# Expert tiles around the last chunk's routing in a decoder layer

## The edit

The routing items become functions that both stages can call. Chunks 0 to 2 are routed inside cross attention as before, and a first table lists 17 tiles that these three chunks are sure to fill. The last chunk's routing items are placed between the first nine tiles of the expert stage, a second table lists the other 22 tiles, and padding is written before tile 17 is loaded. Input buffers go from four to six; two PSUM buffers (`px`, `py`) become single, and two banks (`pr`) serve the routing. TensorE reads its two offsets of a tile before they are used. In the end norm GpSimd adds the two expert rows, VectorE adds the residual and takes statistics, and ScalarE normalizes; the second rows are loaded by ScalarE's queue.

```diff
+FULL = (2 * (T - C) - (E - 1) * P) // P
+REST = TILES - FULL
-XR = 4
+XR = 6
+YR = 4
...
+                    if c >= NC - 2:
+                        route.append(("table", c, 0))
...
+                        final = c == NC - 1
+                        first, amount = (FULL, REST) if final else (0, FULL)
+                        link(nc.vector.tensor_scalar_add(enough[:], counts[:], 0.0 if final else 1.0 - P))
...
-                        sp.wait_ge(s_sent, 16 * 2 * NT)
+                        sp.wait_ge(s_sent, 16 * 2 * TC * (NC - 1))
...
-            px = psum(tail, "px", [P, 2, C])
+            px = psum(tail, "px", [P, C])
+            py = psum(tail, "py", [P, C])
-            py = psum(tail, "py", [P, 2, C])
+            pr = psum(tail, "pr", [P, 2, C])
...
+                                   ((3, 0), "norm", 0), ((4, 0), "x2t", 0), ((4, 0), "x2t", 1), ((5, 0), "logit", 0), ((5, 1), "ltr", 0),
+                                   ((5, 1), "copy", 0), ((6, 1), "gate", 0), ((8, 0), "rank", 0), ((8, 0), "send", 0), ((8, 1), "table", 0)]:
+                side.setdefault(where, []).append((kind, NC - 1, k))
...
                     for i in range(TILES):
+                        if i == FULL:
+                            sp.wait_ge(pads_ready, 2)
+                            sp.dma_start(sent[E * CAP:].rearrange("(b p) d -> p b d", p=P), pads[:, E:]).then_inc(s_out, 16)
+                            sp.wait_ge(tab_ready, 2)
+                            for e in range(E):
+                                row = sp.value_load(pad_at[0:1, e:e + 1], min_val=0, max_val=E * CAP - P)
+                                sp.dma_start(sent[bass.ds(row, P)], pads[:, e]).then_inc(s_out, 16)
+                            sp.wait_ge(s_out, 16 * (E + 1))
+                            sp.wait_ge(s_sent, 16 * 2 * NT)
                         if i >= XR:
-                            sp.wait_ge(s_y[i % XR], 16 * (i // XR))
+                            sp.wait_ge(s_y[(i - XR) % YR], 16 * ((i - XR) // YR + 1))
...
                     turn_in(0)
                     turn_in(1)
-                    hidden(0)
+                    first_layer(0, column_of(0))
                     turn_back(0)
+                    column = column_of(1)
                     for i in range(TILES):
                         if i + 1 < TILES:
-                            hidden(i + 1)
+                            first_layer(i + 1, column)
+                        rows = rows_of(i)
                         if i + 2 < TILES:
+                            column = column_of(i + 2)
                             turn_in(i + 2)
-                        output(i)
+                        side_items(i, 0)
+                        second_layer(i, rows)
+                        side_items(i, 1)
                         if i + 1 < TILES:
                             turn_back(i + 1)
...
+                    for c in range(NC):
+                        act.wait_ge(offset_ready, c + 1)
+                        for n in range(TC * c, TC * (c + 1)):
+                            nc.scalar.activation(x_sb[:, n], x_sb[:, n], ACT.Identity, bias=offset[:, n:n + 1],
+                                                 scale=rstd[:, n:n + 1]).then_inc(normed, 1)
...
-                        dve.wait_ge(rstd_ready, NC + c + 1)
-                        for n in range(TC * c, TC * (c + 1)):
-                            nc.vector.tensor_scalar(x_sb[:, n], x_sb[:, n], mv[:, n, 0:1], rstd[:, n:n + 1],
-                                                    ALU.subtract, ALU.mult).then_inc(normed, 1)
+                        offsets(c)
```

More of the change, by code:

```diff
@@ L79, in psum, with chain @@
         return scope.enter_context(nc.psum_tensor(name, shape, dt))
-    def chain(eng, name):
-        done = Count(sem(name))
+    dve_links = Count(sem("dve_links"))
+    def chain(eng, done):
         def link(ins):
@@ L315, in _ @@
                     def _(dve):
-                        link = chain(dve, "rope_chain")
+                        link = chain(dve, dve_links)
                         dve.wait_ge(s_b, 16 * 5)
@@ L620, in _ @@
                     def _(dve):
-                        link = chain(dve, f"{tag}_dve_chain")
+                        link = chain(dve, dve_links)
                         link(nc.vector.memset(piece_max[:], LOW))
@@ L805, in _ @@
                 def _(dve):
-                    link = chain(dve, f"{tag}_norm_chain")
+                    link = chain(dve, dve_links)
                     def rest_of(c):
@@ L933, in _ @@
                         def _(pool):
-                            link = chain(pool, "rows_chain")
+                            link = chain(pool, Count(sem("rows_chain")))
                             nc.gpsimd.memset(ones_b[:], 1.0).then_inc(set2, 1)
@@ L1056, in _ @@
                         def _(dve):
-                            link = chain(dve, "choose_chain")
+                            link = chain(dve, dve_links)
                             def split(n):
@@ L1154, in decoder_layer @@
             minus_half = sb(tail, "minus_half", [P, TC])
+            rw_sb = [sb(tail, f"rw_{n}", [P, KD, E], F32R) for n in ("first", "rest")]
+            xwc_sb = sb(tail, "xwc_sb", [P, KD, D])
+            iota8 = sb(tail, "iota8", [P, E])
+            tables_sb = sb(tail, "tables_sb", [1, 16 + E * E + TILES + E])
+            places_sb = sb(tail, "places_sb", [P, 2 * NT + SPARE], U32)
+            x2T = [sb(tail, f"x2T_{n}", [P, KD, C], F32R) for n in ("first", "rest")]
+            xd = sb(tail, "xd", [P, 2, TC, ROW])
@@ new lines, in decoder_layer @@
+            gate = sb(tail, "gate", [P, TC, E])
+            top8 = sb(tail, "top8", [P, TC, 8])
+            at8 = sb(tail, "at8", [P, TC, 8], U32)
+            at_f = sb(tail, "at_f", [P, TC, 2])
+            total = sb(tail, "total", [P, TC, 1])
+            hot = sb(tail, "hot", [P, 2, TC, E])
+            hot_b = sb(tail, "hot_b", [P, TC, E], BF16)
+            chosen_b = sb(tail, "chosen_b", [P, 2, E], BF16)
+            in_chunk = sb(tail, "in_chunk", [P, E])
+            rank = sb(tail, "rank", [P, TC, E])
@@ new lines, in decoder_layer @@
+            picked = sb(tail, "picked", [P, 2, TC, E])
+            place_f = sb(tail, "expert_place_f", [P, 2, TC, 1])
+            place = sb(tail, "expert_place", [P, 2, TC, 1], U32)
+            counts = sb(tail, "expert_counts", [1, E])
+            enough = sb(tail, "expert_enough", [1, E])
+            weighed = sb(tail, "weighed", [1, REST * E])
+            tiles_of = sb(tail, "expert_tiles", [1, E, 1])
+            whole_of = sb(tail, "expert_whole", [1, E, 1])
+            ends = sb(tail, "expert_ends", [1, E, 1])
@@ new lines, in decoder_layer @@
+            early = sb(tail, "expert_early", [1, E + 1, 1])
+            jump = sb(tail, "expert_jump", [1, E, 1])
+            passed = sb(tail, "passed", [1, REST, E])
+            over = weighed[:, 0:E * 16].rearrange("o (e m) -> o e m", m=16)
+            spread = weighed[:, 0:E * E].rearrange("o (e f) -> o e f", f=E)
+            found = sb(tail, "found", [1, 3, REST, 1])
+            pad_f = sb(tail, "pad_f", [1, E])
+            oT = o_tok[:, 2 * TC:3 * TC].rearrange("p (k a) d -> p k (a d)", k=KD)
@@ L1170, in decoder_layer @@
                 inverse = sb(stage, "cross_inverse", [P, 2, C // P, GH])
[L1171 to L1203, removed]
                 banks = psum(stage, "banks", [P, 8, C])
@@ new lines, in decoder_layer, with free_of @@
+                made_at, read_by, copied_by = {}, {}, {}
+                for item in route:
+                    if item[0] in ("back", "proj", "x2t", "logit", "ltr", "rank", "table"):
+                        made_at[item] = len(made_at) + 1
+                    if item[0] in ("proj", "x2t", "rank", "table"):
+                        read_by[item] = len(read_by) + 1
+                    if item[0] in ("back", "logit", "ltr"):
+                        copied_by[item] = len(copied_by) + 1
+                def free_of(item):
+                    return (route_read, read_by[item]) if item in read_by else (act_read, copied_by[item])
@@ new lines, in route_pool @@
+                def route_pool(pool, item):
+                    kind, c, _ = item
+                    if kind == "stats":
+                        mine = rstd[:, TC * c:TC * (c + 1)]
+                        pool.wait_ge(var_ready, c + 1)
+                        nc.gpsimd.tensor_tensor(mine, mine, minus_half[:], ALU.pow).then_inc(rstd_ready, 1)
+                    elif kind == "send":
+                        pool.wait_ge(rows_copied, 2 * (c + 1))
+                        pool.wait_ge(gates_ready, c + 1)
+                        pool.wait_ge(place_ready, c + 1)
+                        for q in range(TC):
+                            for k in range(2):
+                                nc.gpsimd.indirect_dma_start(
```

(169 more changed lines are left out.)

431 lines of the change are left out of this document (178 added, 253 removed).

## The program it belongs to

```python
x = layernorm(x + attention(x))
x = layernorm(x + cross_attention(x, ctx))
probs = sigmoid(x @ router_w.T)
topw, sel = top_k(probs, 2)
topw = topw / (topw.sum(-1, keepdims=True) + 1e-20)
h = square(relu(einsum('td,edw->tew', x, W1e)))
y = einsum('tew,ewd->ted', h, W2e)
x = layernorm(x + einsum('ted,te->td', y, combine))   # combine: topw at the chosen experts
```

## The kernel as it stood

| | us |
|---|---|
| median of 3 runs | 1300.15 (1297.92 to 1301.29) |
| the profiled execution's own time | 1311.26 |
| its span | 1309.5 |
| TensorE matmuls busy in the span | 1060.8 |
| VectorE busy | 898.2 |
| ScalarE busy | 579.6 |
| GpSimd busy | 261.3 |

### One profiled run, no edit

How to read it: one execution, slowest core, us unless ns; L and a number is a source line. 1 busy time by engine, 2 the same in 40 slices (tenths; PEclk the granted TensorE clock), 3 DMA queues, 4 the chain that set the end, 5 groups by cost and what they waited for, 6 DMA issues and landing times. The chain is left out here.

```text
span 1309.5 us, 18006 instructions
## 1 busy us (share of the span) xinstructions
PE 1060.8 (81%) x6214; PEld 521.2 (40%) x6214; DVE 898.2 (69%) x1798; ACT 579.6 (44%) x788; POOL 261.3 (20%) x249
## 2 busy tenths in 40 slices
PE   6864999999999999975799679888898615888970
PEld 3532233333333333234588513323232204776750
DVE  3563999898898888218499889888787232454546
ACT  1320246666666666743344216555565401333320
POOL 2223111021021100024200065220201030122224
PEclk9785799999999999997799759999898957999995
DMA  6214067930000000030200044110110021111115
GB/s 235 97 48 107 25 69 81 111 33 1 2 2 1 1 2 2 2 111 24 75 25 26 11 132 116 42 59 25 45 31 28 13 69 60 57 61 58 61 57 185
DMA packets 60538, 71.69 MB, mean 55 GB/s; under 512 B 10332, under 2 KB 53724, under 8 KB 60444
## 3 DMA queue, kind: packets, MB, share of 16 engines
q1 hardware_dynamic: 57036, 61.14, 19.6%
q0 software_dynamic: 3408, 9.34, 1.9%
HBM read 47.01 MB, written 22.85 MB: 53 GB/s over the span
## 5 line engine op out<-in xcount | busy, mean ns | idle before, releaser
L636 DVE TENSOR_REDUCE self_piece_max<-self_max 128x1 f32<-128x512 f32 (+3 forms) x640 | 349.4, 604 | 51.8 <-PE self_max L538 25.3
L603 ACT ACTIVATE self_probs<-self_scores 128x1024 f32<-128x1024 f32 (+3 forms) x320 | 274.1, 896 | 192.4 <-PE self_scores L557 191.4
L538 PE MATMUL self_max<-stack_k,stack_q 96*128 96x512 bf16 (+3 forms) x640 | 209.9, 367 | 12.4 <-DMA stack_k<-kparts 6.5
L1619 DVE TENSOR_REDUCE cross_piece_max<-banks 128x1 f32<-128x512 f32 x256 | 164.2, 684 | 33.4 <-PE banks L1441 31.5
L1583 ACT ACTIVATE cross_probs<-banks 128x1024 f32<-128x1024 f32 x128 | 126.7, 1023 | 109.8 <-PE banks L1504 104.4
L557 PE MATMUL self_scores<-stack_q,stack_k 98*128 98x512 bf16 (+3 forms) x640 | 170.3, 350 | 4.2 <-DMA stack_q<-self_shift 3.0
L568 PE MATMUL self_out<-self_probs,V 128*17 128x512 f32 (+3 forms) x1280 | 148.1, 534 | 2.6 <-ACT self_probs L603 2.0
L538 PEld LDWEIGHTS self_max<-stack_k,stack_q 96*128 96x128 bf16 x640 | 62.1, 98 | 179.4 <-DVE self_piece_max L636 130.4
L504 POOL TENSOR_SCALAR_AFFINE_SELECT self_probs<-self_probs 128x512 f32<-128x512 f32 x64 | 40.8, 637 | 397.1 <-ACT self_probs L603 396.8
L1441 PE MATMUL banks<-kx_few,stackx 97*128 97x512 bf16 x256 | 96.8, 419 | 20.3 <-DVE cross_piece_max L1619 10.7
L1504 PE MATMUL banks<-stackx,kx_few 99*128 99x512 bf16 x256 | 80.2, 398 | 1.4 <-DMA stackx<-cross_shift 1.3
(11 more groups left out here) (267 smaller groups left out, 1608.7 us busy)
## 6 DMA issues: line engine op xcount, KB each, us to landing
stack_q<-qparts SPq DMA_DIRECT2D x96, 64.0 KB, 8.6
stackx<-xparts SPq DMA_DIRECT2D x96, 64.0 KB, 2.3
xin<-sent SPq DMA_DIRECT2D x39, 129.0 KB
stack_k<-kparts SPq DMA_DIRECT2D x18, 256.0 KB, 14.0
yb<-ybuf SPq DMA_DIRECT2D x8, 512.0 KB, 6.9
qparts<-parts SPq DMA_DIRECT2D x8, 384.0 KB, 2.5
kparts<-parts SPq DMA_DIRECT2D x8, 384.0 KB, 2.5
xparts<-xparts_sb SPq DMA_DIRECT2D x8, 384.0 KB, 2.7
```

The costliest lines, as they stand in the source:

```text
L538: mm = nc.tensor.matmul(slot[:, 0:pc["w"]], pc["lhsT"], pc["rhs"], start=True, stop=not pc["diag"])
L603: nc.scalar.activation(probs[:, i % 3, 2 * pair:2 * pair + 2, st["off"]:C], ps[:, 2 * pair:2 * pair + 2, st["off"]:C], ACT.Exp, scale=SCAL ...
L636: nc.vector.tensor_reduce(piece_max[:, u % 2, pc["row"], pc["at"]:pc["at"] + 1], slot[:, 0:pc["w"]], AX.X, ALU.max).then_inc(side_read, 1)
L1619: nc.vector.tensor_reduce(piece_max[:, u % 2, pc["row"], pc["at"]:pc["at"] + 1], slot[:, 0:pc["w"]], AX.X, ALU.max).then_inc(side_read, 1)
```

## A guess before measuring

TensorE was taken to bound the expert stage; the last matmul ends near 1214 instead of 1271 us, 57 us gained, plus 4 us at the end: 61 us, so 1239 us, between 1224 and 1257.

## Measured

The kernel now needs 3.9% less time.

The changed kernel takes 1246.1 us (median, 1244.14 to 1253.15) against 1299.04 us; the ratio is 0.961 with a 95% interval of 0.9557 to 0.9662, so about 53 us less, where 61 were forecast. The two profiled executions have spans of 1309.5 and 1246.3 us. They differ by 63 us, 10 more than the medians: the one of before lies 12 us above its median and the one of after 2, and 4.7 us of the difference lie ahead of everything that the change moves in time (the last result of attention ends at 1032.73 and at 1028.00 us). Sums of single stretches are therefore good to some microseconds only.

What follows compares the result with a forecast made beforehand.

Steps and rivals of the forecast that it cites:

- Started early, the first tile's transpose at about 1037 us: Start of the expert stage: 17 tiles can start when the last chunk leaves attention; first transpose at about 1037, before 1091.78.
- First result 8 us later: First expert tile: its result was put 8 us after its first transpose, at about 1037 us.
- 3.9 us a tile: Expert tiles: offsets read ahead and six input buffers give 3.9 us a tile, 148 us for 38 more.
- TensorE bounds the stage before: Expert stage before the change: TensorE bounds its 39 tiles, 4.6 us each, or 4.34 undisturbed between 1134.02 and 1168.71.
- The slower case, tiles of 8.5 us: First 17 tiles: routing items stretch each to about 8.5 us, padding holds tile 17; about 1306 us, slower given 0.03.
- The routing among the tiles costs 19 us and the padding about 2: Between tiles: the last chunk's routing, before a 32 us chain, costs some 19 us; tile 17's second-table wait about 2.
- 4 us from the end norm: End of the kernel: VectorE gives 16 normalizations, 5.5 us, to ScalarE; the last four still run, so 4 us gained.
- The sum: Whole kernel: 57 us from the last matmul ending earlier and 4 us at the end, in all 61 us.

## Afterwards

### Why the prediction was right in sign and range, and where it missed

**The main cause.** The change gains about 53 us of 1299 because it does two things at once, and each makes the other worth more. With the routing put back ahead of the first tile, and only the shorter tile and the changed end left, the kernel took 1278.2 us (ratio 0.984). With four input buffers put back, and TensorE's reads of its two offsets put back to just before their use, only the early start and the changed end were left, and the kernel took 1286.7 us (0.991). In the traces of the kernel before and the changed one, the first tile starts 53.2 us sooner after attention, and the 38 results behind the first one, with the routing now among them, take 160.5 us where they took 168.8. The product of the two ratios would be 0.975; both together gave 0.961. The further 1.4%, some 18 us, fits with what the traces show: 14 us of stalls that the early start makes, and that six buffers bridge where four do not. The single `px` and `py` were kept in all these runs, so what they cost was not measured by itself.

**Started early, the first tile's transpose at about 1037 us: right.** It came at 1033.89, of which 4.7 us are attention that ended earlier in this execution. The gap of 59 us is now 5.9.

**First result 8 us later: 5 us too short.** It took 13.2, for which the forecast had given no row; before, it was 10.3. TensorE had done nothing for 6.65 us ahead of it. The table by stretches of the kernel after (us, then busy time and count of PE, PEld, DVE, ACT and POOL, granted clock, DMA share, GB/s) shows the clock behind this pause:

```profile
1033.00:1044.00 11.00, 7.53 (x20) 5.15 (x21) 2.23 (x4) 1.93 (x4) 1.44 (x2) 0.50 0.23 70
1044.00:1087.00 43.00, 39.93 (x271) 34.03 (x270) 28.55 (x89) 17.10 (x35) 8.95 (x9) 0.99 0.17 50
1087.00:1124.00 37.00, 29.19 (x172) 25.29 (x170) 19.57 (x48) 10.86 (x22) 15.36 (x16) 0.91 0.42 134
1124.00:1208.00 84.00, 81.62 (x536) 70.51 (x534) 49.13 (x89) 32.13 (x66) 21.79 (x23) 1.00 0.21 66
```

A granted clock of 0.50 is the lower level, 1.2 of 2.4 GHz. The first layer's six products took 2.94 us there and 1.38 to 1.40 later. Before, the first tile came after a pause as well, of 32.66 us, and its first layer was as slow, but the second tile's was not. The chain of waits, two lines of the kernel before and then three of the kernel after:

```profile
1093.68 2.94 PE ph L98 x6
...
1098.77 1.67 PE ph L98 x6
```

```profile
1036.40 2.94 PE ph L101 x6
...
1041.85 2.58 PE ph L101 x6
...
1044.75 0.87 PE pr L1270 x8
```

So the 2.9 us over the kernel before are 0.6 in which the second transpose waits for the single `px`, 1.3 by which the second tile's first layer, with the transposes ahead of it, is longer at the lower clock (3.7 against 2.4 us), and 1.0 ahead of the first output product, where the first transposes of the routing (`pr`) stand.

**3.9 us a tile: right, a little high.** Measured 3.68 where nothing else runs. With four buffers alone put back it was 4.04, with the late reads alone 3.89, with both 4.41. The forecast's reading that TensorE bounds the stage before holds for the stretch that it read (1134 to 1169 us); over the whole stage the loop of four buffers stood on the chain of waits too, at 29% of it. The slower case, tiles of 8.5 us, did not come: the first ones took 4.8.

**The routing among the tiles costs 19 us and the padding about 2: the sum right, the split not.** Tiles 0 to 14 took 67.1 us for 14 results, 15.6 more than at 3.68 each; from tile 14 to 15, where the load of tile 17 stands, it was 8.79, so 5.1 more. That is 20.7 together. The costliest place of the routing is the second table on VectorE. In the timeline of the kernel after, with idle time and its end in brackets:

```profile
1086.27 0.15 DVE L1407 COPY expert_counts<-pr 1x8 f32<-1x8 f32 x1
...
1091.61 0.67 DVE L2001 TENSOR_TENSOR hT_rest<-pt,hT_first 128x512 fp32r<-128x512 f32 x1
...
1092.34 1.23 PE L1904 MATMUL py<-w_first,hT_rest 128*128 x4 [2.49 <-DVE hT_rest L2001]
```

Over 5 us of linked small operations stand in front of the eviction that the next tile's output needs; tile 9's result came 7.77 us after tile 8's. What keeps the padding's part from being larger was not said in the forecast: six buffers let the load of tile 16 depend on the scatter of tile 10. With four it depends on that of tile 12, and the stall was 5.4 us longer.

**4 us from the end norm: this step failed.** The forecast took 5.5 us of VectorE's busy time, less the last normalizations, as time of the end. The end stayed at 38.6 to 38.7 us, and with VectorE's norm and the single load queue put back it was 39.35. In all three, the last normalization ended 24.0 us after GpSimd's first addition began. Of the kernel before:

```profile
1282.29 4.63 POOL L1793 TENSOR_TENSOR x_sb<-x_sb,yb 128x1024 f32<-128x1024 f32 x2 [9.61 <-DMA yb<-ybuf]
...
1303.48 2.83 DVE L1950 TENSOR_SCALAR x_sb<-x_sb,norm_mv,norm_rstd 128x256 f32<-128x256 f32 x8
```

Of the kernel after:

```profile
1220.10 4.63 POOL L1848 TENSOR_TENSOR second<-second,o_tok 128x1024 f32<-128x1024 f32 x2 [10.76 <-DMA second<-ybuf]
...
1229.89 2.33 POOL L1848 TENSOR_TENSOR second<-second,o_tok 128x1024 f32<-128x1024 f32 x1
...
1230.88 1.36 DVE L2036 TENSOR_SCALAR norm_rstd<-norm_mv 128x4 f32<-128x4 f32 x1
...
1232.25 1.23 DVE L2029 TENSOR_TENSOR x_sb<-x_sb,second 128x1024 f32<-128x1024 f32 x1
1232.32 2.03 POOL L1853 TENSOR_TENSOR norm_rstd<-norm_rstd,minus_half 128x4 f32<-128x4 f32 x1
...
1234.33 2.34 POOL L1848 TENSOR_TENSOR second<-second,o_tok 128x1024 f32<-128x1024 f32 x1
...
1236.70 1.22 DVE L2029 TENSOR_TENSOR x_sb<-x_sb,second 128x1024 f32<-128x1024 f32 x1
...
1240.08 4.04 ACT L1979 ACTIVATE x_sb<-x_sb,norm_offset,norm_rstd 128x256 f32<-128x256 f32 x8 [1.22 <-DVE norm_offset L2041]
```

From 1227.95 to 1238.80 us GpSimd takes a root in 2.0 us and adds in 2.3, in turn and with at most 0.1 us between, and VectorE's addition starts 0.03 us after GpSimd's ends, every 4.45 us. So GpSimd seems to set the pace there; no run made its part shorter, so that is read from the trace and not tested. VectorE's last statistics come 1.4 us sooner after the first addition than before (19.7 against 21.1 us), but then ScalarE has eight slices to normalize at once, the third chunk's and the last one's: 4.04 us, where VectorE took 2.83. Behind the last normalization the end of the span came 2.2 us later, and 3.2 before. That 1.0 us was lost again ahead of the first addition, which began 12.5 us after the last result, and 11.3 before. All eight loads, issued in 2.7 us from two queues, let the first addition start 9.2 us after the first load's issue; from one queue it was 8.0 in the kernel before, which took 6.9 us to issue them, and 8.9 with VectorE's norm and the single queue put back. The Trainium skill, page "DMA: Bandwidth & Descriptors", section "Issuing engines are not separate DMA queues", states that queues of several engines run on the same 16 DMA engines and save only the time of issue; this case agrees, as the issue became 4 us shorter and the first addition did not come sooner.

**The sum.** Between the traces, without attention's 4.7 us, the gain is 58.5 us where 61 were forecast: 4 less at the end, 5 less at the first result and 1.5 less at the gap, and 8 more from 0.22 us a tile over 38 tiles. The medians differ by 53 us; the 5 us in between cannot be placed, since the traces differ by 10 us more than the medians do.

### What to carry to other kernels

When work is pulled into a pipeline that shares its queues, look for the queue in which a long item blocks a short one (here eight sends ahead of a scatter), and size the ring for that delay and not only for the steady rhythm: two buffers more were worth some 27 us. Judge the parts of a combined change by taking each away from the whole as well as by adding it alone; here the two halves alone gave 1.6% and 0.9%, and together 3.9%. An engine's busy time is not time of the kernel: of 5.5 us taken from VectorE at the end, the end became no shorter. Ask what each of its steps waits for, and what the new engine takes for the last of them.

### What the runs showed of the hardware

A VectorE instruction can wait out a GpSimd one inside its own recorded length. In the changed kernel the operation on 128x4 elements at 1230.88 us took 1.36 us, where its like on the last chunk took 0.17, and it ended at 1232.24, 0.02 us after GpSimd's addition that began at 1229.89. VectorE's addition of 128x1024 took 3.34 us while GpSimd's second addition ran, and 1.22 to 1.23 in the other chunks. The Trainium skill, page "SBUF — State Buffer", section "SBUF: two separate sides", states that an instruction of VectorE with two SBUF inputs or in a 2-port mode and one of GpSimd need a shared port pair, an exclusive lock that is held for the whole instruction. The addition, which has two SBUF inputs, agrees with it; whether the operation on 128x4 runs in such a mode no trace shows. No run here separated the two engines, so that the lock is the cause is not shown.

GpSimd's indirect sends took 0.96 to 0.99 us each with 0.3 us between them, one of eight 1.59: 10.5 us for eight of 128 rows in the changed kernel. The scatter of tile 8, behind them in the same queue, began 0.3 us after the last.
